# Reordering the head loop of a fused token, attention and expert block: token norm with q, k, v ahead of the attention norm, gates' softmax one round later, inverse deviation by a power on GpSimd

## What was changed

- Head loop, `first`: the token norm (`ln_t`) runs alone at k = 0 to 5 and q, k, v follow at k = 6, 7, 8 (before: 11, 12, 13). The attention's norm (`ln_y`) follows the output product, which moves from k = 0 to 2; its variance is at k = 9 and its spreading at k = 12 (before: 5 and 9).
- The denominators' reciprocals and the division of the contexts move from the end of the round to k = 0 and 1 of the next head loop. The gates' softmax and ranks on VectorE move from k = 11, 12 of the expert loop to k = 6, 7 of the next head loop, their split on GpSimd and the transposition behind them (before: the last thing in the round).
- ScalarE adds the epsilon only (Identity in place of Sqrt); GpSimd raises to the power -0.5 (before: a reciprocal on VectorE).
- GpSimd's split of q and k, one block at the end of its head loop before, is four pieces, one behind each of `maximum_parts(4)` to `(7)`. The copy to `h2` comes after `maximum_parts(0)`, `kept` (now h0 + beta) at the end of the round; h1 is one VectorE instruction (gamma in it), and ScalarE's z2 is gone.
- SyncE issues the stores of v before those of the first four heads' contexts. The steps of the expert loop move by 1 to 4 places, and ScalarE's Exp for the router is its last step.

```diff
 # TensorE, head loop
+                if k == 0:
+                    if begins:
+                        mean(6, h0[:, 1 - p, :]).then_inc(ln_t.mean_mm, 1)
+                elif k == 1 and begins:
+                    variance(1).then_inc(ln_t.var_mm, 1)
+                elif k == 2 and ends:
+                    mm(P[:, 6, 0:L], wo_s[:, :], cfm[:, :], start=True, stop=True).then_inc(wo_mm, 1)
...
-                elif k == 11 and there(i + 1):
+                elif k == 6 and begins:
+                    pe.wait_ge(ln_t.ready, i + 2)
                     mm(P[:, 6, 0:L], wqkv_s[:, 0, :], xn1[:, 1 - p, :], start=True, stop=True).then_inc(q_mm, 1)
...
-                elif k == LAST and there(i - 1):
-                    pe.wait_ge(comb_split, i)
+                elif k == 10 and there(i - 2):
+                    pe.wait_ge(comb_split, i - 1)
                     for t, s in TILES:
                         last = mm(P[0:GATES, 6, s:s + RT], comb_parts[:, t, :, :].rearrange("p c e -> p (c e)"),
                                   ident_h[0:RT, 0:RT], start=True, stop=True)
 # GpSimd
+            def split_qk(n, b):
+                qk = qkvT[:, 0:2, :]
+                if n == 0:
...
+                    split.link(copy(parts[:, :, 0, :], qk))
+                elif n == 1:
+                    split.link(tt(left[:, :, :], qk, parts[:, :, 0, :], ALU.subtract))
+                elif n == 2:
+                    split.link(copy(parts[:, :, 1, :], left[:, :, :]))
+                    split.end()
+                else:
+                    tt(parts[:, :, 2, :], left[:, :, :], parts[:, :, 1, :], ALU.subtract).then_inc(parts_ready, 1)
+
+            def inverse_deviation(n, count, f):
+                pool.wait_ge(n.sd_ready, count)
+                tt(rstd[:, f, :], sd[:, f, :], mhalf_s[0:RT, :].unsqueeze(1).to_broadcast([RT, f.stop - f.start, 3]),
+                   ALU.pow).then_inc(n.rstd_ready, 1)
...
                 def __call__(self, i, p):
-                    if there(i - 3):
-                        base(i, p)
-                    if there(i - 1):
-                        copy(kept[:, :], h0[:, 1 - p, :]).then_inc(kept_ready, 1)
                     for h in range(H):
                         if there(i):
                             maximum_parts(i, h)
+                        if h == 0 and there(i - 3):
+                            base(i, p)
+                        if h == 1 and there(i + 1):
+                            inverse_deviation(ln_t, i + 2, slice(1, 2))
                         if there(i - 4):
                             products(h, i - 4, p)
-                    if there(i + 1):
-                        split_qk(i + 1)
+                        if h == 4 and there(i - 2):
+                            split_gates(i - 2)
+                        if h >= 4 and there(i + 1):
+                            split_qk(h - 4, i + 1)
+                        if h == 5 and there(i - 1):
+                            inverse_deviation(ln_y, i, slice(0, 1))
                     if there(i - 4):
                         features(i - 4, p)
-                    if there(i - 1):
-                        split_gates(i - 1)
+                    if which:
+                        inverse_deviation(ln_b, i, slice(which[0], which[-1] + 1))
+                    if there(i):
+                        keep(i, p)
 # ScalarE
-                A(sd[:, f, :], P[0:RT, 6, 3 * f.start:3 * f.stop].rearrange("p (h t) -> p h t", t=3), ACT.Sqrt,
+                A(sd[:, f, :], P[0:RT, 6, 3 * f.start:3 * f.stop].rearrange("p (h t) -> p h t", t=3), ACT.Identity,
                   bias=eps_s[0:RT, :]).then_inc(n.sd_ready, 1)
 # SyncE
+                    if there(i + 1):
+                        store_v(i + 1)
                     if there(i):
                         sp.wait_ge(ctx_out, i * 2 + 1)
...
                         store_contexts(0)
                     if there(i + 1):
-                        store_v(i + 1)
                         store_qk(i + 1)
```

More of the change, by code:

```diff
@@ L63, in __init__, with start @@
         self.eng, self.s, self.per_round, self.n, self.r = eng, s, per_round, 0, 0
-    def start(self, r):
-        self.n, self.r = 0, r
+    def start(self, r, done=0):
+        self.n, self.r = done, r
     def link(self, ins):
@@ L315, in store_v @@
                                  qkvT[j * DH:(j + 1) * DH, 2, :].rearrange("d (h t) -> d h t", h=H)).then_inc(v_stored, 16)
+                    if j == 0 and known(b, 2):
+                        sp.wait_ge(den_in, (b - 1) * 16)
+                    if j == 1 and known(b, 2):
+                        sp.wait_ge(cfm_in, (b - 1) * 16)
             def store_qk(b):
@@ L331, in load_heads @@
                         sp.dma_start(dst[n * DH:(n + 1) * DH, f, :, :], qk_d[:, a, pair[a], :, :]).then_inc(qk_in, 16)
+                    if a == 0 and known(b, 2):
+                        sp.wait_ge(wo_mm, b - 1)
             def store_contexts(c):
@@ L367, in __call__ @@
                     if there(i):
+                        if there(i - 1) and not there(i + 1):
+                            sp.wait_ge(wo_mm, i)
                         sp.wait_ge(sum_stored, (i + 1) * 16 * 2)
@@ L402, in mean, with variance @@
                 return mm(P[:, bank, 0:L], mean_w[:, :], src, start=True, stop=True)
[L404 to L411, removed]
+            def variance(half):
+                for t, s in TILES:
+                    last = mm(P[0:RT, 6, 3 * half + t:3 * half + t + 1], sq[:, half, s:s + RT], mean_w[:, 0:1],
+                              start=True, stop=True)
+                return last
             def spread(half, bank):
@@ L429, in first @@
             def first(k, i, p):
-                which = halves(i - 1, i + 1)
-                if k == 0 and there(i - 1):
-                    pe.wait_ge(cfm_ready, i)
+                ends, begins = there(i - 1), there(i + 1)
+                if k == 0:
+                    if known(i, 2) and there(i - 2):
+                        pe.wait_ge(lg_ready, i - 1)
+                    if known(i, 4) and there(i - 4):
+                        pe.wait_ge(proj_out, (i - 3) * 3)
+                    if begins:
+                        pe.wait_ge(h0_ready, i + 2)
+                        pe.wait_ge(text_ready, i + 2)
+                        mean(6, h0[:, 1 - p, :]).then_inc(ln_t.mean_mm, 1)
+                elif k == 1 and begins:
+                    pe.wait_ge(ln_t.squared, i + 2)
+                    variance(1).then_inc(ln_t.var_mm, 1)
+                elif k == 2 and ends:
+                    if begins:
+                        pe.wait_ge(ln_t.sd_ready, i + 2)
+                    pe.wait_ge(cfm_ready, i)
+                    mm(P[:, 6, 0:L], wo_s[:, :], cfm[:, :], start=True, stop=True).then_inc(wo_mm, 1)
+                elif k == 3 and ends:
+                    pe.wait_ge(y1_ready, i)
+                    mean(6, y1[:, :]).then_inc(ln_y.mean_mm, 1)
+                elif k == 5 and begins:
+                    pe.wait_ge(ln_t.diag_ready, i + 2)
+                    if ends:
+                        pe.wait_ge(ln_y.centred, i)
+                    spread(1, 6).then_inc(ln_t.bc_mm, 1)
+                elif k == 6 and begins:
+                    pe.wait_ge(ln_t.ready, i + 2)
+                    mm(P[:, 6, 0:L], wqkv_s[:, 0, :], xn1[:, 1 - p, :], start=True, stop=True).then_inc(q_mm, 1)
+                elif k == 7 and begins:
+                    pe.wait_ge(q_out, i + 2)
+                    mm(P[:, 6, 0:L], wqkv_s[:, 1, :], xn1[:, 1 - p, :], start=True, stop=True).then_inc(k_mm, 1)
+                elif k == 8 and begins:
+                    pe.wait_ge(k_out, i + 2)
+                    mm(P[:, 6, 0:L], wqkv_s[:, 2, :], xn1[:, 1 - p, :], start=True, stop=True).then_inc(v_mm, 1)
+                elif k == 9 and ends:
+                    pe.wait_ge(ln_y.squared, i)
+                    if begins:
+                        pe.wait_ge(v_out, i + 2)
+                    variance(0).then_inc(ln_y.var_mm, 1)
+                elif k == 10 and there(i - 2):
+                    pe.wait_ge(comb_split, i - 1)
+                    if ends:
+                        pe.wait_ge(ln_y.sd_ready, i)
+                    for t, s in TILES:
+                        last = mm(P[0:GATES, 6, s:s + RT], comb_parts[:, t, :, :].rearrange("p c e -> p (c e)"),
+                                  ident_h[0:RT, 0:RT], start=True, stop=True)
+                    last.then_inc(comb_tr, 1)
+                elif k == 12 and ends:
+                    pe.wait_ge(ln_y.diag_ready, i)
@@ L470, in second @@
+                    spread(0, 6).then_inc(ln_y.bc_mm, 1)
             def second(k, i, p):
@@ L487, in second @@
                     last.then_inc(ln_b.mean_mm, 1)
-                elif k == 2 and which:
-                    variance(ln_b, i - 1, which)
-                elif k == 5 and which:
+                elif k == 3 and which:
+                    pe.wait_ge(ln_b.squared, i)
```

(150 more changed lines are left out.)

153 lines of the change are left out of this document (39 added, 114 removed).

## What the kernel has to compute

```python
# x: 64 images, txt: 64 x 128 x 128; D = 128, 8 heads of 16, 272 tokens per image
h = _L0_tok_ref(x, W, b, cls_token, pos_emb)          # 143 patches @ W + b, cls in front, + pos_emb
h = concatenate([h, txt], axis=1)
h = h + _L0_attn_ref(_layernorm(h), ...)              # softmax attention on xn = norm(h):
                                                      #   out = context @ Wo.T + bo + xn
                                                      #   norm(out) * gamma + beta
h = h + _L0_ffn_ref(_layernorm(h), ...)               # 8 experts, gates = softmax(logits), top 2 of 8,
                                                      #   erf gelu, hidden 256
h = h + _L1_attn_ref(_layernorm(h), ...)              # delta-rule memory over the 64 images
h = h + _L1_ffn_ref(_layernorm(h), ...)               # one of 16 experts per image
# _layernorm(x): (x - mean) / sqrt(var + 1e-5)
```

## Baseline

| | before |
|---|---|
| median of 3 runs | 5942.43 us (5941.55 to 5965.57) |
| profiled execution, its own time | 5949.69 us |
| span of the profile | 5947.9 us |
| PE matmul busy | 5033.2 us (85%) |
| PEld busy | 3799.7 us (64%) |
| DVE busy | 2856.0 us (48%) |
| ACT busy | 2776.7 us (47%) |
| POOL busy | 1632.5 us (27%) |
| mean granted TensorE clock | 0.723 |

### One profiled run, no edit

How to read it: one execution, slowest core, us unless ns; L and a number is a source line. 1 busy time by engine, 2 the same in 40 slices (tenths; PEclk the granted TensorE clock), 3 DMA queues, 4 the chain that set the end, 5 groups by cost and what they waited for, 6 DMA issues and landing times. The chain is left out here.

```text
span 5947.9 us, 138504 instructions
## 1 busy us (share of the span) xinstructions
PE 5033.2 (85%) x51650; PEld 3799.7 (64%) x51650; DVE 2856.0 (48%) x5184; ACT 2776.7 (47%) x5234; POOL 1632.5 (27%) x3374
## 2 busy tenths in 40 slices
PE   4788998998889998898888888888679898898666
PEld 3566666666666666566666666666458788788555
DVE  2344444444444444444444444444366666666355
ACT  2455555555555455555555555555433333333233
POOL 1233333333333333333333333333322111221000
PEclk5677777877777777777788877877855555555676
DMA  3343343344334334434433433343142322231222
GB/s 59 38 59 52 50 57 62 49 53 67 48 51 59 58 49 53 67 48 52 63 54 49 54 66 48 52 64 47 41 87 67 70 60 60 60 68 30 62 69 63
DMA packets 727167, 336.36 MB, mean 57 GB/s; under 512 B 580572, under 2 KB 665652, under 8 KB 725452
## 3 DMA queue, kind: packets, MB, share of 16 engines
q1 hardware_dynamic: 726860, 331.79, 34.8%
HBM read 197.34 MB, written 134.25 MB: 56 GB/s over the span
## 5 line engine op out<-in xcount | busy, mean ns | idle before, releaser
L558 PE MATMUL P<-x,w_s 128*128 128x272 f32 x2048 | 728.7, 489 | 15.8 <-ACT gl L883 15.8
L1092 DVE TENSOR_TENSOR hs<-gl,P 128x544 f32<-128x544 f32 x512 | 368.8, 721 | 699.6 <-ACT gl L883 392.9
L1066 DVE TENSOR_REDUCE nmx<-P 91x3 f32<-91x816 f32 x512 | 512.8, 1002 | 384.9 <-PE P L524 355.4
L565 PE MATMUL P<-hs,w_s 128*128 128x272 f32 x2048 | 652.1, 447 | 0.0
L558 PEld LDWEIGHTS P<-x,w_s 128*128 128x128 f32 x2048 | 464.9, 239 | 234.9 <-issue 87.7
L883 ACT ACTIVATE gl<-P,vec_s 128x272 f32<-128x272 f32 x1024 | 435.6, 486 | 306.7 <-PE P L558 304.0
L524 PE MATMUL P<-ks,qs 96*91 96x136 bf16 (+1 forms) x3072 | 345.0, 262 | 232.2 <-DMA ks<-qk_d 206.7
L876 ACT ACTIVATE qs<-P 3x272 bf16<-3x272 f32 x512 | 196.7, 384 | 705.9 <-PE P L584 698.2
L524 PEld LDWEIGHTS P<-ks,qs 96*91 96x91 bf16 (+1 forms) x3072 | 285.7, 150 | 315.3 <-DMA ks<-qk_d 213.7
L901 ACT ACTIVATE pT<-P 91x816 f32<-91x816 f32 x512 | 432.5, 845 | 53.0 <-PE P L539 45.5
L565 PEld LDWEIGHTS P<-hs,w_s 128*128 128x128 f32 x2048 | 392.5, 213 | 80.7 <-issue 27.7
(11 more groups left out here) (204 smaller groups left out, 9506.1 us busy)
## 6 DMA issues: line engine op xcount, KB each, us to landing
kin<-feat_d SPq DMA_DIRECT2D x68, 768.0 KB, 8.9
feat_d<-feat SPq DMA_DIRECT2D x128, 318.5 KB
xb<-in_x SPq DMA_DIRECT2D x64, 429.0 KB, 4.5
qk_d<-parts SPq DMA_DIRECT2D x512, 51.0 KB, 7.0
qs<-qk_d SPq DMA_DIRECT2D x384, 68.0 KB, 2.3
ks<-qk_d SPq DMA_DIRECT2D x384, 68.0 KB, 2.3
feat_d<-feat SPq DMA_DIRECT2D x64, 315.0 KB
rd<-read_d SPq DMA_DIRECT2D x192, 45.5 KB
```

What stands on the lines that cost most here:

```text
L558: last = mm(P[:, 2 * (e % 2) + k, 0:L], w1_s[:, e, k * D:(k + 1) * D], x2[:, p, :], start=True, stop=True)
L565: last = mm(P[:, 7, 0:L], w2_s[:, e, k, :], hs[:, e, k, :], start=False, stop=(e == E1 - 1 and k == 1))
L1066: V.tensor_reduce(nmx[:, h % 2, :], P[0:RT, 0:2, 0:3 * HALF].rearrange("p a (t c) -> p t a c", t=3), AX.XY, ALU.max, negate=True).then_inc ...
L1092: V.tensor_tensor(hs[:, e, :, :], gl[:, e % 2, :, :], P[:, 4 + e % 2, 0:L].unsqueeze(1).to_broadcast([128, 2, L]), ALU.mult)\
```

## A guess before measuring

The prediction took TensorE to bound the rounds touched (busy 2288 of 2600 us in 40 rounds). Its terms, 220 - 30 + 50 = 240 us (4%), gave a likeliest time of 5700 us, range 5570 to 5860 us.

## On the chip

The kernel now needs 5.4% more time.

The changed kernel takes 6275.15 us (median of 4 runs, 6270.81 to 6282.26) against 5952.74 us: slower, ratio 1.0542, 95% interval 1.0512 to 1.0572. The profiled execution took 6270.81 us.

A forecast was written before the change was run, and what follows sets the result against it.

The forecast's parts named there:

- GpSimd's maxima and `ks` make TensorE wait 2.3 us each per round; three quarters of it goes: At the round's start and end: three quarters of 4.6 us of waits goes, 3.4 us per round, 220 us.
- The last piece of `parts` (q and k split for the store) ends some 5 us earlier: q, k, v come 2.5 heads earlier, so this piece and its stores come some 5 us earlier, covering a 2.1 us wait.
- GpSimd takes back 0.5 us per round, 30 us: Added GpSimd power, and up to 1.2 us of split per head in heads 4 to 7, cost 0.5 us per round.
- the way to the other side that I named: GpSimd, loaded in heads 4 and 5, delays the maxima; TensorE waits 2 us in three heads; about 6090 us; slower 0.11.
- Denser work lifts the clock and gives back 0.8 us per round: In the round's first 16 us, at clock 0.54, denser work may lift the clock: 0.8 us per round, 50 us.

## Looking back

### Why the prediction was wrong

The main cause of the 322 us is TensorE's granted clock: a round of the changed kernel spends 35.4 us at the 1.2 GHz level where one of the kernel before spends 27.5. It does so in three stretches of some 14, 10 and 14 us where there were two, and the new one stands behind a new 3.1 us wait in head 4, which GpSimd causes: it waits 3.27 us for the gates, with the pieces of the maxima that TensorE needs behind them in its queue. (Low time here is the time per round at the 1.2 GHz level, summed over windows of 1 us from 1350 to 3950 us of the profile as twice one less the granted clock; idle is TensorE's idle time per round.) Per round the changed kernel is 5.6 us longer, 5.15 us of that in TensorE's busy time, for the same work, and 0.45 us in its idle time; over 64 rounds that makes 358 us, if the first and last rounds, which hold less work, are counted as full.

Shown by runs:

- With the token norm's power moved by one head (6143.94 us) the same code, with the same waits but for one of 0.4 us, has rounds of 64.5 and of 72 us in turn. The longer ones hold one more low stretch, of 14 us in the expert loop, and their low stretch in head 4 lasts 17 us for 13.5.
- A GpSimd hold in head 4, put alone into the kernel before, took it to 6511.79 us (ratio 1.0948). It added 1.9 us of idle time per round and 9.5 us to the round, and low time went from 27.5 to 44.8 us.
- The two GpSimd blocks of head 4 moved one head on: 5872.91 us (0.9876), low 24.8 us. With Sqrt and reciprocal in place of the power, and the wait in head 4 left in: 5976.47 us (1.0055), low 24.9 us at 8.2 us of idle time, the changed kernel's being 8.3.

Point by point:

- *GpSimd's maxima and `ks` make TensorE wait 2.3 us each per round; three quarters of it goes.* Half right. The `ks` wait went, and so did the one at the start of the round. But TensorE's idle time rose by 0.45 us per round where I had it fall by 2.9 (3.4 less 0.5). The new order put its own waits in: 3.1 us in head 4, 0.5 us in head 1 (behind the power), and 0.75, 0.55 and 1.5 us in head 0 (133.9 / 37 = 3.6 and 27.7, 20.5 and 55.5 over 37 rounds). I counted what left the path and not what entered it: the token mean as the first thing of head 0 stands behind two maxima and the sum of h0 on VectorE.
- *The last piece of `parts` (q and k split for the store) ends some 5 us earlier.* Wrong. From the `vaug` copy of its round to its start it took 30.7 us before (2034.62 less 2003.97) and 35.8 us after (2046.67 less 2010.83). q and k came earlier, and the pieces, one to a head, waited for the heads. The `ks` wait went all the same, because TensorE came for it later still: 67.0 us behind the `vaug` copy (2077.81 less 2010.83) where it had come after 55.0 (2061.07 less the wait of 2.11, less 2003.97). In the faster kernel with the blocks one head on the wait was back in 16 of 41 rounds.
- *GpSimd takes back 0.5 us per round, 30 us.* The mis-sized term, and the way to the other side that I named: GpSimd hands the maxima over late. I had 2 us in three heads; it was 3.1 us in one and 0.5 in another. I had priced GpSimd's busy time (1.2 us of split) and not that it stands still in its queue for another engine: 3.27 us for the gates.
- *Denser work lifts the clock and gives back 0.8 us per round.* Wrong in sign, and the step that decides. About half of the busy time at the low clock is lost (one expert's four down products take 2.12 us there and 1.13 at full clock). With idle at the low clock left out that is (35.4 - 1.0) / 2 = 17.2 us per round after and (27.5 - 2.2) / 2 = 12.6 before, 4.6 us more; 0.55 us of the round's 5.6 us is neither this nor idle time and is not explained. Waits of the same sum, spread over three places, stood ahead of three low stretches. Before, the two longest stood close together, at the round's end and the next one's start, and in 18 of 40 rounds shared one low stretch of some 17 us.
- The same account holds for every kernel run. Take idle time and half of the busy time at the low clock off the round, and what is left is 44.0 to 45.7 us in all nine. After: 70.54 - 8.26 - 17.21 = 45.1. With the hold: 74.41 - 9.70 - 20.72 = 44.0. With both undone: 64.40 - 5.65 - 13.21 = 45.5.

Times are medians of all runs, the other columns of the profiled execution; that one took 5822.5 us for the kernel with both GpSimd blocks one head on and 5861.6 us for the one with both edits.

| kernel | time us | round us | idle us | low us |
|---|---|---|---|---|
| before | 5952.7 | 64.9 | 7.8 | 27.5 |
| changed | 6275.2 | 70.5 | 8.3 | 35.4 |
| changed, gates' split one head on | 6328.3 | 71.7 | 7.0 | 40.9 |
| changed, token norm's power one head on | 6143.9 | 68.2 | 7.8 | 32.3 |
| changed, power undone in the head loop | 5987.9 | 65.6 | 8.2 | 25.3 |
| changed, power undone | 5976.5 | 65.3 | 8.2 | 24.9 |
| changed, both GpSimd blocks one head on | 5872.9 | 63.4 | 6.7 | 24.8 |
| changed, blocks on and power undone | 5837.9 | 64.4 | 5.7 | 27.5 |
| before, with a hold in head 4 | 6511.8 | 74.4 | 9.7 | 44.8 |

What stays open: why the same 0.8 us wait of the variance in the expert loop is followed by a drop in one round and not in the next. The kernel before had that wait and a low stretch behind it too (2042 to 2056 us). The stretch it lacks is head 4's. With the blocks moved one head on, that one goes and the expert loop's stays; with the power undone, head 4's stays and the expert loop's goes; with both undone the expert loop's is back. So either edit leaves two stretches, or fewer, of three, and that is most of its gain, but how a power in head 1 reaches a stretch that begins some 50 us behind the `vaug` copy is not shown, nor can I foretell from a trace which small edit will do so: the gates' split moved alone made things worse, and its mechanism was not taken further. The clock's share was not tried by itself, with TensorE kept busy through the wait of head 4. The Trainium skill (TensorE: Matmul & The Clock Gate, "A second HAM failure mode: psum-queue depth-cycling") tells of a kernel whose TensorE pauses briefly between groups of matmuls and whose clock goes to and fro between its two levels for it. These traces agree, with drops behind waits of 3.1 us and 0.8 us in the changed kernel and of 1.9 us with the gates' split moved alone.

ScalarE's relief was real and off the path. With the power undone ScalarE loads its function tables eight times per round and no longer twice (319 loads in 40 rounds against 73 in 37), at 1.28 us each: three more for Sqrt (120, 154.0 us) and three more ahead of its other functions. Yet that kernel is 299 us faster. The Trainium skill (ScalarE: Activation LUTs, "What ACT_TABLE_LOAD costs") gives 1283 ns for the load itself, and the trace agrees (1.28 us each). TensorE hardly waited for them: its idle time was 8.2 us per round.

### What to carry to other kernels

Where TensorE bounds and its clock has two levels, count the gaps and where they lie, not only their sum: nine kernels here had 5.7 to 9.7 us of idle time per round, and 25 to 45 us at the low clock. When work moves on an in-order engine, ask for each item what it waits for and who stands behind it; a short instruction that waits 3 us for another engine is a 3 us block for all that follows, so put it behind what the bounding engine needs next. And try the move by one place before judging a reordering: two blocks moved by one head took this one from 5.4% over the kernel before to 1.2% under it, and one of the two moved alone to 6.3% over it.

### What the runs showed of the hardware

- In several of these kernels the rounds do not spread in length but fall on a few values: 68 (12) and 72 us (24) in the changed kernel, 72 in all 35 with the gates' split moved alone, 65 in 36 of 39 with the power undone. A round is longer by a step when it holds more low-clock time: in the changed kernel the 12 rounds of 68 us are the ones whose low stretch in the expert loop lasts some 7 us, and in the 24 rounds of 72 us it lasts some 14 us.
- After many of the waits at full clock, some as short as 0.8 us, the granted clock fell to 0.50, in the last 1.5 us of the wait or up to 3 us behind it. In the changed kernel it stayed there for 10 to 14 us (some 7 us in 12 of the stretches), and for 17 us in some of the others, though TensorE was busy almost without a break (10.00 of 10.00 us from 2038 to 2048). What decides whether a wait is followed by a drop is not shown.
- GpSimd's power took 0.85 us on 91x3 and 1.32 us on 91x6; VectorE's reciprocal of 91x6 took 0.18 us. The power's own time does not show in TensorE's idle time: with Sqrt and reciprocal in its place that was 8.2 for 8.3 us per round.
